# Partition sums of the weight scales and the bias product by GpSimd instead of TensorE, with two ScalarE reorderings, in a post-norm transformer block

### What does this kernel compute?

```python
# x: (8, 1024, 256)
qkv = einsum('bsd,fd->bsf', x, W) + b;  q, k, v = split(qkv, 3)
attn = softmax(einsum('bik,bjk->bij', q, k) / 256, axis=1)      # over i, the queries
x = layernorm(x + einsum('bij,bjk->bik', attn, v))
def ternary(w):                                                # FF = 1024
    scale = maximum(mean(abs(w)), 1e-8)
    return clip(round(w / scale), -1, 1)
h = gelu(einsum('bsd,fd->bsf', x, ternary(W1)) + b1)            # exact gelu
x = layernorm(x + einsum('bsf,df->bsd', h, ternary(W2)) + b2)
```

### What does the change do?

The three sums over partitions (the bias product, and the row sums of the magnitudes of each FFN weight) are no longer matmuls with ones on TensorE into PSUM, but three `partition_all_reduce` instructions on GpSimd, which read and write SBUF. They stand at the head of GpSimd's list, ahead of all low parts of the values. ScalarE takes the second weight's four magnitude parts in score tiles 0 and 1 (two each) and its sign in tile 2; before, the sign was in tile 0 and the parts in tiles 1 to 4. VectorE sums those parts in tile 2 instead of tile 5. Scaling the bias product into v_bias moves from VectorE's setup to ahead of the first values tile. The waits of TensorE on scale_set and dot_set go. Last, ScalarE takes the high part of the first half's transpose (t_high(0)) ahead of the fifth normalisation (normalise(4)) and no longer behind it.

```diff
-        abs_part, part_sum = sb("abs_part", [P, 2, PARTS]), sb("part_sum", [P, 2, 2])
-        dot_sum = sb("dot_sum", [P, 2])
+        abs_part, part_sum = sb("abs_part", [P, 2, PARTS]), sb("part_sum", [P, 2])
+        dot_sum = sb("dot_sum", [P, 1])
+        total, dot_total = sb("total", [P, 2]), sb("dot_total", [P, 1])
@@ TensorE
-                pe.wait_ge(bqk_set, 2)
-                products(ps_dot, [(ones[:], dot_sum[:])]).then_inc(dot_psum, 1)
...
                 elif j == 3:
                     pe.wait_ge(bias_set, 1)
-                    pe.wait_ge(dot_set, 1)
-                elif j == TPH:
-                    pe.wait_ge(scale_set, W1 + 1)
...
-            def totals(n):
-                pe.wait_ge(abs_summed, n + 1)
-                pe.wait_ge(v_taken, [1, 7][n])
-                products(ps_sums, [(ones[:], part_sum[:, n, :])]).then_inc(abs_psum, 1)
...
-                    elif i == 2:
-                        pe.wait_ge(scale_set, W2 + 1)
...
-            score_half(1, 0); totals(W1); score_half(1, 1)
+            scores(1)
...
-            totals(W2); scores(7)
+            scores(7)
@@ ScalarE
                 p_high(j)
-                if j == 0:
+                if j < 2:
+                    sums(W2, [2 * j, 2 * j + 1])
+                elif j == 2:
                     sign(W2)
-                elif j <= PARTS:
-                    sums(W2, [j - 1])
...
+            t_high(0)
             normalise(4)
-            t_high(0)
@@ VectorE
-                nc.vector.tensor_reduce(dot_sum[:, 0:1], bqk[:], AX_X, ALU.add).then_inc(bqk_set, 1)
+                nc.vector.tensor_reduce(dot_sum[:], bqk[:], AX_X, ALU.add).then_inc(bqk_set, 1)
...
-                dve.wait_ge(dot_psum, 1)
-                nc.vector.tensor_scalar(v_bias[:, D:D + 1], ps_dot[:, 0:1], SCALE, None, ALU.mult).then_inc(dot_set, 1)
...
             def take_values(j):
                 if j == 0:
+                    dve.wait_ge(dot_summed, 1)
+                    dve.wait_ge(const_set, CONSTS)
+                    nc.vector.tensor_scalar(v_bias[:, D:D + 1], dot_total[:], SCALE, None, ALU.mult).then_inc(dot_set, 1)
...
             def thresholds(n):
-                dve.wait_ge(abs_psum, n + 1)
-                nc.vector.tensor_scalar(scale[:, n:n + 1], ps_sums[:, 0:1], 1.0 / (D * FF), MIN_SCALE,
+                dve.wait_ge(total_set, n + 1)
+                nc.vector.tensor_scalar(scale[:, n:n + 1], total[:, n:n + 1], 1.0 / (D * FF), MIN_SCALE,
...
-                if j == 5:
+                if j == 2:
                     abs_sums(W2)
@@ GpSimd
+            def totals(n):
+                pool.wait_ge(abs_summed, n + 1)
+                nc.gpsimd.partition_all_reduce(total[:, n:n + 1], part_sum[:, n:n + 1], P,
+                                               bass.bass_isa.ReduceOp.add).then_inc(total_set, 1)
+
+            pool.wait_ge(bqk_set, 2)
+            nc.gpsimd.partition_all_reduce(dot_total[:], dot_sum[:], P, bass.bass_isa.ReduceOp.add).then_inc(dot_summed, 1)
+            totals(W1)
+            totals(W2)
             pool.wait_ge(const_set, CONSTS)
             for j in range(TILES):
                 v_low(j)
```

More of the change, by code:

```diff
@@ L65, in postln_block_kernel @@
         PART = D * FF // P // PARTS
-        abs_part, part_sum = sb("abs_part", [P, 2, PARTS]), sb("part_sum", [P, 2, 2])
-        dot_sum = sb("dot_sum", [P, 2])
+        abs_part, part_sum = sb("abs_part", [P, 2, PARTS]), sb("part_sum", [P, 2])
+        dot_sum = sb("dot_sum", [P, 1])
+        total, dot_total = sb("total", [P, 2]), sb("dot_total", [P, 1])
         scale, cut = sb("scale", [P, 2]), sb("cut", [P, 2])
-        CONSTS = 8
+        CONSTS = 6
         xt_hi, xt_lo = sb("xt_hi", [P, DC, S], F32R), sb("xt_lo", [P, DC, S], F32R)
@@ L127, in postln_block_kernel @@
         ps_g = [psum[:, bank, :] for bank in (4, 5, 7, 6)]
-        ps_dot = psum[:, 2, 2 * DC:2 * DC + 2]
         ps_v = [psum[:, bank, 0:DV] for bank in (6, 7, 3, 2, 6, 7, 6, 7)]
-        ps_sums = psum[:, 6, 0:2]
         ACC = [7, 4, 6, 5, 1, 7, 4, 6, 7, 4, 6, 7, 4, 6, 7, 5]
@@ L150, in postln_block_kernel @@
         const_set, bqk_set, dot_set = sem("const_set"), sem("bqk_set"), sem("dot_set")
-        m_psum, bias_psum, dot_psum = sem("m_psum"), sem("bias_psum"), sem("dot_psum")
+        m_psum, bias_psum, dot_summed = sem("m_psum"), sem("bias_psum"), sem("dot_summed")
         m_hi_act, m_hi_dve, m_lo_set = sem("m_hi_act"), sem("m_hi_dve"), sem("m_lo_set")
         wv_hi_set, wv_lo_set, wb_hi_set, wb_lo_set, bias_set = sem("wv_hi_set"), sem("wv_lo_set"), sem("wb_hi_set"), sem("wb_lo_set"), sem("bias_set")
-        sign_set, abs_set, abs_summed, abs_psum = sem("sign_set"), sem("abs_set"), sem("abs_summed"), sem("abs_psum")
+        sign_set, abs_set, abs_summed, total_set = sem("sign_set"), sem("abs_set"), sem("abs_summed"), sem("total_set")
         scale_set, cut_set, tern_set = sem("scale_set"), sem("cut_set"), sem("tern_set")
@@ L643, in setup @@
                 nc.vector.memset(zero[:], 0.0).then_inc(const_set, 1)
-                nc.vector.memset(part_sum[:], 0.0).then_inc(const_set, 1)
-                nc.vector.memset(dot_sum[:], 0.0).then_inc(const_set, 1)
                 nc.vector.memset(v_bias[:, D + 1:DV], 0.0).then_inc(const_set, 1)
@@ L649, in setup @@
                 nc.vector.tensor_tensor(bqk[:], bq_bk[:, :, 0], bq_bk[:, :, 1], ALU.mult).then_inc(bqk_set, 1)
-                dve.wait_ge(const_set, CONSTS)
                 dve.wait_ge(bqk_set, 1)
-                nc.vector.tensor_reduce(dot_sum[:, 0:1], bqk[:], AX_X, ALU.add).then_inc(bqk_set, 1)
+                nc.vector.tensor_reduce(dot_sum[:], bqk[:], AX_X, ALU.add).then_inc(bqk_set, 1)
                 dve.wait_ge(m_psum, 1)
@@ L690, in abs_sums @@
                 dve.wait_ge(abs_set, PARTS * (n + 1))
-                nc.vector.tensor_reduce(part_sum[:, n, 0:1], abs_part[:, n, :], AX_X, ALU.add).then_inc(abs_summed, 1)
+                nc.vector.tensor_reduce(part_sum[:, n:n + 1], abs_part[:, n, :], AX_X, ALU.add).then_inc(abs_summed, 1)
             def thresholds(n):
-                dve.wait_ge(abs_psum, n + 1)
-                nc.vector.tensor_scalar(scale[:, n:n + 1], ps_sums[:, 0:1], 1.0 / (D * FF), MIN_SCALE,
+                dve.wait_ge(total_set, n + 1)
+                nc.vector.tensor_scalar(scale[:, n:n + 1], total[:, n:n + 1], 1.0 / (D * FF), MIN_SCALE,
                                         ALU.mult, ALU.max).then_inc(scale_set, 1)
```

### Where does the old version spend its time?

How to read it: one execution, slowest core, us unless ns; L and a number is a source line. 1 busy time by engine, 2 the same in 40 slices (tenths; PEclk the granted TensorE clock), 3 DMA queues, 4 the chain that set the end, 5 groups by cost and what they waited for, 6 DMA issues and landing times.

```text
span 103.5 us, 1618 instructions; the slowest of 8 cores (101.3 to 103.5 us)
## 1 busy us (share of the span) xinstructions
PE 97.5 (94%) x551; PEld 85.3 (82%) x551; DVE 78.1 (75%) x168; ACT 60.9 (59%) x103; POOL 32.9 (32%) x66
## 2 busy tenths in 40 slices
PE   5998999999999999999999999999999999999940
PEld 5867998788888888888888889688888989899930
DVE  1037368689999999998958988779988787694771
ACT  4006589399994999779600422538899546962021
POOL 0000000002232433544800844882193152405250
PEclk9997699999999999999999999999999999999999
DMA  2889999800000000000000000000000000100222
GB/s 41 164 270 321 319 301 366 277 1 0 0 3 0 0 0 9 0 0 0 0 0 0 0 0 6 3 0 0 0 0 0 0 6 29 72 3 0 101 101 101
DMA packets 2456, 6.46 MB, mean 62 GB/s; under 512 B 272, under 2 KB 784, under 8 KB 2192
## 3 DMA queue, kind: packets, MB, share of 16 engines
q1 hardware_dynamic: 2448, 6.36, 19.6%
HBM read 5.31 MB, written 1.05 MB: 61 GB/s over the span
## 4 chain that ended last, share of the span: by engine, by line
PE 74%; DMA 6%; DVE 6%; POOL 5%; issue 3%; ACT 2%; SPq 1%; POOLq 1%; DVEq 0%; ACTq 0%
PE psum L221 59%; PE psum L380 7%; DMA p_f<-in_x_t 6%; POOL rstd L905 3%; PE psum L379 3%; PE psum L293 2%; PE psum L298 2%; DVE stats L754 1%; DVE x L746 1%; DVE x1t_lo L788 1%; DVE x L736 1%; POOL shift L909 1%; PE psum L376 1%; POOL neg_mean L903 1%; PE psum L402 1%
## 5 line engine op out<-in xcount | busy, mean ns | idle before, releaser
L380 PE MATMUL psum<-v_hl,p_hi 128*128 128x512 f32 x56 | 20.0, 395 | 0.0
L539 ACT ACTIVATE x<-x,shift,rstd 128x256 f32<-128x256 f32 x11 | 6.6, 600 | 22.1 <-POOL shift L909 22.1
L379 PE MATMUL psum<-v_hl,p_lo 128*128 128x256 f32 x56 | 15.7, 280 | 0.0
L891 POOL TENSOR_TENSOR v_scaled<-v_f,p_rsum 128x256 f32<-128x256 f32 x8 | 5.7, 718 | 27.8 <-DVE p_rsum L723 27.7
L556 ACT ACTIVATE p_f<-psum,column 128x512 f32<-128x512 f32 x16 | 10.8, 688 | 3.9 <-PE psum L221 3.8
L221 PE MATMUL psum<-xt_hi,g_lo 128*128 128x512 f32 x32 | 12.7, 396 | 0.0
L221 PE MATMUL psum<-xt_hi,g_hi 128*128 128x512 f32 x32 | 12.5, 391 | 0.0
L221 PE MATMUL psum<-xt_lo,g_hi 128*128 128x512 f32 x32 | 12.5, 391 | 0.0
L727 DVE TENSOR_TENSOR p_lo<-p_f,p_hi 128x1024 fp32r<-128x1024 f32 x8 | 11.9, 1488 | 0.5 <-ACT p_hi L529 0.5
L380 PEld LDWEIGHTS psum<-v_hl,p_hi 128*128 128x128 f32 x56 | 10.5, 188 | 2.1
L524 ACT ACTIVATE p_f<-psum,s_bias 128x1024 f32<-128x1024 f32 x8 | 8.9, 1112 | 4.5 <-DVE s_bias L719 4.4
(11 more groups left out here) (106 smaller groups left out, 227.3 us busy)
## 6 DMA issues: line engine op xcount, KB each, us to landing
tern_raw<-in_w_t SPq DMA_DIRECT2D x2, 1024.0 KB, 12.0
x<-in_x SPq DMA_DIRECT2D x2, 512.0 KB, 14.1
out<-x SPq DMA_DIRECT2D x3, 256.0 KB, 2.4
wqk<-in_w_qk SPq DMA_DIRECT2D x2, 257.0 KB, 3.9
p_f<-in_x_t SPq DMA_DIRECT2D x2, 256.0 KB, 6.4
p_f<-in_x_t SPq DMA_DIRECT2D x1, 512.0 KB, 8.2
wv_raw<-in_w_v SPq DMA_DIRECT2D x1, 256.0 KB, 7.4
out<-x SPq DMA_DIRECT2D x2, 128.0 KB, 1.8
```

Source lines behind the costliest of these rows:

```text
L379: nc.tensor.matmul(*low, start=False, stop=False)
L380: last = nc.tensor.matmul(*high, start=False, stop=j == TILES - 1)
L539: nc.scalar.activation(x1[:, i, :], x1[:, i, :], ACT.Identity, bias=shift[:, k:k + 1], scale=rstd[:, k:k + 1]).then_inc(normed_act, 1)
```

### How fast was the old version?

| | |
|---|---|
| time, median of 2 runs | 104.28 us (104.12 to 104.42) |
| profiled execution, own time | 105.32 us |
| its span on the slowest core (core 7) | 103.5 us (cores 101.3 to 103.5) |
| busy: PE, DVE, ACT, POOL | 97.5, 78.1, 60.9, 32.9 us |
| chain that ended last | PE 74%, DMA 6%, DVE 6%, POOL 5% |
| VectorE, idle before an operation between 22.6 and 49.0 us | none listed |
| first matmul of the mixes starts | 44.35 us |
| POOL, first operation after its memsets of constants / last low values tile begins | 23.64 us / 50.93 us |

### Faster or slower?

Slower: a run takes 3.4% more time than it did.

| | before | changed kernel |
|---|---|---|
| time, median | 104.57 us | 108.55 us |
| ratio | | 1.0336 (95% interval 1.0281 to 1.039) |
| profiled execution, span of the slowest core | 103.5 us | 106.7 us (cores 102.9 to 106.7) |

The account below looks back on a forecast made before the run. The prediction took TensorE as the bound, with VectorE as full through the score tiles. Gains of 0.8 us less 0.2 us of loss gave about 103.6 us, range 102.7 to 106.6.

Parts of the forecast that it names:

- GpSimd starts the low values at about 30 us: GpSimd's low values: start at about 30 instead of 23.6 us, with until the mixes at 44.35 us.
- this switch back: GpSimd after the new instruction: the switch back delays low values beyond 44 us; slower by over 2% given 0.21.
- a late bias total: Bias total 5 us late, with 1 us of slack: VectorE and scores stall 3 to 4 us, giving 107.5 us.
- The mixes' slack: GpSimd's low values, begun at about 30 us, have until the mixes at 44.35 us.
- TensorE's wait for the first total: Score tile 1: TensorE stands 0.44 us for VectorE's part sum before the first weight's total; removed by the change.
- the second total's place: On TensorE the second weight's total delays the next score matmul by about 0.13 us; removed by the change.
- The transpose's high part ahead of the fifth normalisation: ScalarE's reordering: takes up to 0.81 us from VectorE's wait, gains about 0.3 us on TensorE.
- VectorE's wait for GpSimd: After the part sum VectorE waits for GpSimd's sum, estimated at 0.6 to 1.5 us; 0 to 0.5 us is lost.

### Why was the prediction wrong?

The prediction was 103.6 us (102.7 to 106.6), a small gain (its own terms, 104.28 less 0.8 and plus 0.2, give 103.7); measured were 108.55 us, 3.4% over the kernel before. The main cause is that the third sum on GpSimd, with the 7 us of silence behind it, makes the low parts of the values late, so that TensorE waits in the first mixes and then loses its clock. With that one sum put back on TensorE, and all else of the change kept, the kernel took 102.77 us (ratio 0.9888), and with the low values merely held back to 36 us in the kernel before it took 109.28 us (1.049).

The step that failed: that GpSimd starts the low values at about 30 us, has until the mixes at 44.35 us, and so costs nothing. On the slowest core they started at 35.75 us, and TensorE, by core, stood for them for 2.7 to 4.1 us. Three things were wrong in the step.

1. The start. On the slowest core the first operation of the low values reads (start us, us, operation, idle time before it; "issue" is a wait for nothing that the profile shows):

```profile
35.75 0.60 POOL L870 TENSOR_TENSOR v_scaled<-v_f,p_rsum 128x256 f32<-128x256 f32 x1 [7.49 <-issue]
```

GpSimd is silent for 6.7 to 7.8 us between the last cross-partition sum and the next tensor_tensor, on all cores, and again for 6.8 to 7.8 us when that sum was the first weight's. Between two of the sums it isn't: the next one starts 0.1 us after its input. The prediction named this switch back as a way to the other side, but left it out of its sum and worked out the 107.5 us of that way from a late bias total, which came 4.9 us before its use. That 107.5 lies near the 108.55 is luck, and its range ended below it, at 106.6. The Trainium skill, GPSIMD Engine Reference, section 2.1 Instruction dispatch, says that the first call to a freshly loaded GpSimd kernel pays a code load of about 6 us that no instruction in the profile shows; the silence measured here is 0.7 to 1.8 us longer, and no instruction stands in it. That it is a load of code, the traces don't show: the DMA engines moved 0 GB/s in most of it (core 1; from and to us, length, busy us and count for PE, PEld, DVE, ACT and POOL, granted clock, DMA share, GB/s), and the queues for instructions moved as much in both kernels.

```profile
29.00:32.00 3.00, 3.00 (x15) 2.49 (x14) 2.96 (x6) 3.00 (x3) 0.00 (x0) 1.00 0.00 0
32.00:35.00 3.00, 3.00 (x17) 2.59 (x17) 2.84 (x5) 3.00 (x6) 0.00 (x0) 1.00 0.00 0
```

2. The rate. The first tile, undisturbed, takes 1.62 us from 35.75 to the next tile's start at 37.37 us. At that rate the fifth low part would have been ready at 43.7 us (35.75 + 4 x 1.62 + 1.48), 0.6 us behind TensorE's need at about 43.1. It was ready at 46.9 us, 11.1 us after the start. The late start and the slow rate are both needed for the loss: begun right behind the third sum, at 28.3 us, and with the same 11.1 us, it would have been ready at 39.4 us, by this estimate, and TensorE would not have waited. The long operations stand beside VectorE's p_lo, which reads two tensors from SBUF; timeline of the changed kernel, core 1:

```profile
37.27 1.22 DVE L706 TENSOR_TENSOR p_lo<-p_f,p_hi 128x1024 fp32r<-128x1024 f32 x1
37.37 1.58 POOL L870 TENSOR_TENSOR v_scaled<-v_f,p_rsum 128x256 f32<-128x256 f32 x1
...
43.46 0.72 POOL L874 TENSOR_TENSOR v_hl<-v_scaled,v_hl 128x256 fp32r<-128x256 f32 x1
43.64 1.62 DVE L706 TENSOR_TENSOR p_lo<-p_f,p_hi 128x1024 fp32r<-128x1024 f32 x1
44.33 1.41 POOL L870 TENSOR_TENSOR v_scaled<-v_f,p_rsum 128x256 f32<-128x256 f32 x1
```

Where p_lo starts first it takes 1.22 us, and GpSimd's operation that starts 0.1 us later takes 1.58 us, about 1.0 more than alone. Where GpSimd is already at work, p_lo takes 1.62 us instead of 1.22. The Trainium skill, SBUF — State Buffer, section "SBUF: two separate sides", says that the two engines share one port pair as an exclusive lock, and that the one that comes second waits out the other's instruction; these rows agree with it, though each delay is some 0.1 us shorter than the full remainder of the other's instruction. No run here took this contention away, so its share of the lateness is read from the trace and not tested.

3. The need. The mixes' slack was taken at their start, but the first mix asks for five low parts within 1.4 us, and everything that comes late is paid by TensorE at once.

The price of that lateness has two parts, the wait and the clock. In the kernel before, TensorE takes the fifth part 1.41 us after the first mix begins. In the changed kernel it does so 2.7 to 4.1 us later than that, by core: this is the wait. What the first mixes (from TensorE's first mix matmul to VectorE's first residual, 10.37 us before) lost beyond it is the clock's: 0.1 to 0.2 us on the two cores whose clock stayed up, 1.5 to 1.7 us on five cores, and 2.8 us behind a wait of 3.9 on the slowest, whose granted clock was at half for over 6 us (first mixes 17.05 us). With the waits filled by 14 matmuls without use the granted clock was 1.0 over the first mixes on all cores, and the time was 106.15 us, some 1.5 us better by the ratios. On six cores that work outlasted the wait by 0.2 to 0.5 us, so this 1.5 us is a rough figure for the clock's share and rather too low. The prediction had no term for the clock. The Trainium skill, TensorE: Matmul & The Clock Gate, section "What's actually happening", puts it as "the default state is throttled, and activity releases the throttle"; the windows of the slowest core, 0.59 us busy of 3 at a mean clock of 0.86, then 0.50 (of the two levels, 1.2 GHz), agree.

What held: the gains. TensorE's wait for the first total and the second total's place were given 0.5 us. The score stage (first score matmul to first mix matmul, 28.47 us before) became 0.6 us shorter with only the first weight's and the bias's sums off TensorE and 0.8 us with all three. The transpose's high part ahead of the fifth normalisation was given 0.3 us; alone it gave 0.55 us (ratio 0.9947, 0.9919 to 0.9975), and 0.3 is still inside that interval. VectorE's wait for GpSimd, given up to 0.5 us of loss, was 0.20 us of idle, against 0.16 us that it had waited for TensorE in the kernel before: a sum over 128 partitions of one column takes 0.38 us when GpSimd is ready for it. The bias total, feared as late, was ready at 10.1 us and used at 15.0. The gains are 1.2 us in all, as the kernel with only the third sum moved back shows, against a loss of 4.7 us by that sum (4.5% of 104.3).

### What carries over to other kernels?

A change of GpSimd's kind of instruction costs about 7 us of silence on that engine here, so cross-partition sums belong where it is idle anyway, all before the first ordinary operation that others wait for; one late sum moves the whole queue behind it. With the silence over by 27 us it cost nothing that shows here. Take the time of a side engine's queue with the switch in it and at the rate that it has beside VectorE, and compare it with each consumer's need, not with the first. And a wait of TensorE amid dense work may be paid again in its clock: 1.5 to 2.8 us here, behind waits of 2.7 to 4.1 us.

### What was not expected of the hardware?

- The third sum took 1.28 us on all cores, the second 0.38 us; during the third VectorE's p_lo (1.22 us, from 26.80 us) was running. The first began at 8.5 to 9.95 us; on the slowest core (9.58 us) that is 3.5 us after its input was ready at 6.06 us, with idle time marked "issue".
- p_lo on 128x1024 takes 1.22 us while GpSimd rests and 1.54 us beside it, yet the score stage was only 0.1 us shorter when all low values were held back to 36 us.
- The same program had cores that kept the clock at 1.0 through the wait (first mixes 13.19 and 13.52 us) and cores that lost it for about 3 to 7 us (mean clock 0.91 to 0.81 over the 18 us from 41 to 59 us; first mixes up to 17.05 us), so the slowest core, which sets the time, is the one with the longest loss. With the low values held back in the kernel before, all eight cores waited 2.8 us, equal to within 0.03 us, and seven lost the clock and one kept it; what decides that is not shown.
